# Router beside the actor in one operand, logits turned by the choices' product, all scores turned in one matmul, the second half's tokens turned one tile later

## The edit

The router's weights stand beside the actor's in one operand (50 columns of the actor, padding to 64, 8 of the router), and one matmul for each half of the tokens gives both. The 8 rows of logits are copied by VectorE beside the hidden values, and the choices' weights have an identity for them, so that the eight choice matmuls turn the logits too. All eight tiles of scores are turned in one matmul and evicted in one copy instead of eight and two. The second half's tokens are turned behind tile 1 instead of tile 0, and their high and low parts and copies stand behind the work of tile 1 on ScalarE and VectorE. Gelu stands at tile 2 and Exp at tile 4; largest values and the first part of the counts at tile 3, ranks and the rest at tile 4, scores at tile 5. V_SCORES, the tile at which the scores are turned, goes from 4 to 7, and V_WIDE, the first tile with a scaling, from 9 to 11. Five small loads become three.

```diff
@@ -71,6 +71,9 @@
 LABEL = 1.0 / 1024
 TIE = 1e-30
 ACTOR_PAD = 64
+HEADS = ACTOR_PAD + EXPERTS
+CHOICE_WIDTH = 16
+HEAD_BANKS = [6, 5]
 PART_BANK = 7
 SUM_BANKS = [4, 5]
 SCALED_RING = 3
@@ -82,7 +85,7 @@
 DOWN_BANKS = [4, 5, 6]
 WIDE_RING = 3
 UNITS = HALVES * EXPERTS
-V_SCORES, V_WIDE = 4, 9
+V_SCORES, V_WIDE = 7, 11
 SCALE_FIRST = (0, UNITS - 3)
 MIX = -1
 ORDER = [[0, 0, 1, 1, 2, 2, 3, 3, 4, 4, 5, 5, 6, 6, 7, MIX, 7, MIX, MIX, MIX, MIX],
@@ -222,10 +225,9 @@
         gu_lo = sb("gu_lo", [P, W_TILES, 2, P], F32R)
         dn_lo = sb("dn_lo", [P, W_TILES, DIM], F32R)
         table_junk = sb("table_junk", [P, 1])
-        wr = sb("wr", [P, EXPERTS])
-        wa1 = sb("wa1", [P, ACTOR])
+        w_head = sb("w_head", [P, HEADS])
         ba1 = sb("ba1", [ACTOR, 1])
-        wa2 = sb("wa2", [ACTOR + 1, MAX_K])
+        w_pick = sb("w_pick", [HEADS, CHOICE_WIDTH])
         alignment = ExitStack()
@@ -285,7 +287,7 @@
         xT = sb("xT", [P, TILES * P])
         xT_hi = sb("xT_hi", [P, TILES * P], F32R)
         xT_lo = sb("xT_lo", [P, TILES * P], F32R)
-        actor = sb("actor", [ACTOR_PAD, TILES * P])
+        actor = sb("actor", [HEADS, TILES * P])
         logit = sb("logit", [P, TILES, EXPERTS])
         shifted = sb("shifted", [P, TILES, EXPERTS])
         prob = sb("prob", [P, TILES, EXPERTS])
@@ -299,7 +301,8 @@
         act = sb("act", [P, 2, HALF_TOKENS])
         act_hi = sb("act_hi", [P, ACT_RING, HALF_TOKENS], F32R)
         act_lo = sb("act_lo", [P, ACT_RING, HALF_TOKENS], F32R)
-        scoreT = sb("scoreT", [EXPERTS, TILES * P])
+        score = sb("score", [P, EXPERTS, TILES])
+        scoreT = sb("scoreT", [EXPERTS * TILES, P])
         score_wide = sb("score_wide", [P, WIDE_RING, HALF_TOKENS])
         score_mix = sb("score_mix", [P, MIXED, HALF_TOKENS])
         mix_sum = sb("mix_sum", [P, HALF_TOKENS])
@@ -471,8 +474,7 @@
             sp.dma_start(ctxb[:], ctx_blk).then_inc(ctxb_in, 16)
             sp.dma_start(gu_w[:], w_gu).then_inc(weights_in, 16)
             sp.dma_start(dn_w[:], w_down).then_inc(weights_in, 16)
-            for dst, src in ((wr[:], w_router), (wa1[:], w_a1), (ba1[:], b_a1), (wa2[0:ACTOR, :], w_a2),
-                             (wa2[ACTOR:ACTOR + 1, :], b_a2)):
+            for dst, src in ((w_head[:], w_heads), (ba1[:], b_a1), (w_pick[:], w_choice)):
                 sp.dma_start(dst, src).then_inc(router_in, 16)
             for group in range(GROUPS - 1):
@@ -504,8 +506,8 @@
                 for expert, first, end in mix_pieces(m):
                     sp.dma_start(score_mix[first:end, m, :], score_row(h, expert, end - first)).then_inc(mix_score_in[m], 16)
-            sp.wait_ge(scoreT_ready, HALVES)
-            sp.dma_start(bass.AP(score_dram.tensor, 0, [[TILES * P, EXPERTS], [1, TILES * P]]), scoreT[:]).then_inc(score_stored, 16)
+            sp.wait_ge(scoreT_ready, 1)
+            sp.dma_start(bass.AP(score_dram.tensor, 0, [[P, EXPERTS * TILES], [1, P]]), scoreT[:]).then_inc(score_stored, 16)
             sp.wait_ge(score_stored, 16)
             for v in range(V_LAST + 1):
                 for u in range(UNITS):
@@ -697,8 +699,6 @@
             roots(1)
             whole_tokens(0)
             nc.scalar.activation(table_junk[:], ones[:, 0:1], ACT.Silu).then_inc(act_step, 1)
-            high_tokens(1)
-            whole_tokens(1)
             def silu_tile(v):
                 sc.wait_ge(gu_psum, v + 1)
@@ -714,10 +714,8 @@
             for v in range(V_TOTAL + 1):
                 if v == V_SCORES + 1:
-                    for h in range(HALVES):
-                        sc.wait_ge(scoreT_psum, h + 1)
-                        nc.scalar.activation(scoreT[:, h * 512:(h + 1) * 512], bank[6 + h][0:EXPERTS, :], ACT.Copy)\
-                            .then_inc(scoreT_ready, 1)
+                    sc.wait_ge(scoreT_psum, 1)
+                    nc.scalar.activation(scoreT[:], bank[7][0:EXPERTS * TILES, 0:P], ACT.Copy).then_inc(scoreT_ready, 1)
                 for h in range(HALVES):
                     if v == v_mix(h):
                         sc.wait_ge(down_psum, tiles_of(h, MIX)[-1] + 1)
@@ -726,15 +724,21 @@
                         nc.scalar.activation(mix_sum[:], bank[7][:], ACT.Copy).then_inc(mix_ready, 1)
                 if v < V_TOTAL:
                     silu_tile(v)
-                if 1 <= v <= V_TOTAL:
+                if v == 1:
+                    high_tokens(1)
+                if 1 <= v <= V_TOTAL and v != 2:
                     high_part(v - 1)
                 if v == 1:
+                    high_part(1)
+                    whole_tokens(1)
+                if v == 2:
                     sc.wait_ge(actor_ones, 1)
                     for h in range(HALVES):
-                        sc.wait_ge(actor_psum, h + 1)
-                        sc.wait_ge(router_in, 80)
-                        nc.scalar.activation(actor[0:ACTOR, h * 512:(h + 1) * 512], bank[4 + h][0:ACTOR, :], ACT.Gelu_apprx_tanh,
+                        sc.wait_ge(heads_psum, h + 1)
+                        sc.wait_ge(logits_kept, h + 1)
+                        nc.scalar.activation(actor[0:ACTOR, h * 512:(h + 1) * 512], bank[HEAD_BANKS[h]][0:ACTOR, :], ACT.Gelu_apprx_tanh,
                                              bias=ba1[:, 0:1]).then_inc(actor_ready, 1)
+                if v == 4:
                     sc.wait_ge(shifted_ready, 1)
                     nc.scalar.activation(prob[:], shifted[:], ACT.Exp).then_inc(exp_ready, 1)
             sc.wait_ge(result_ready, 3)
@@ -954,18 +958,23 @@
             normed_sum(tiles1)
             dve.wait_ge(xn2_ready, TILES)
             keep_sum(0)
-            low_tokens(1)
-            keep_sum(1)
             def wide(a, n):
                 return a.unsqueeze(2).to_broadcast([P, TILES, n])
             top, total_prob, inv, best, where, spare = tile1
+            chosen = bank[7][:, 0:TILES * CHOICE_WIDTH].rearrange("p (n e) -> p n e", n=TILES)
+            def keep_logits(h):
+                dve.wait_ge(heads_psum, h + 1)
+                nc.vector.tensor_copy(actor[ACTOR_PAD:HEADS, h * 512:(h + 1) * 512], bank[HEAD_BANKS[h]][ACTOR_PAD:HEADS, :]).then_inc(logits_kept, 1)
             def largest():
-                dve.wait_ge(router_psum, 1)
-                link(nc.vector.tensor_copy(logit[:], bank[6][:, 0:64].rearrange("p (n e) -> p n e", n=TILES)))
+                dve.wait_ge(choice_psum, 1)
+                link(nc.vector.tensor_copy(logit[:], chosen[:, :, MAX_K:MAX_K + EXPERTS]))
                 link(nc.vector.tensor_reduce(out=top[:], in_=logit[:], axis=AX.X, op=ALU.max))
                 nc.vector.tensor_tensor(out=shifted[:], in0=logit[:], in1=wide(top[:], EXPERTS), op=ALU.subtract)\
                     .then_inc(shifted_ready, 1)
@@ -981,10 +990,9 @@
                                              op=ALU.is_gt))
                 link(nc.vector.tensor_reduce(out=rank[:], in_=pair2[:], axis=AX.X, op=ALU.add))
-            def counts():
-                dve.wait_ge(choice_psum, 1)
-                link(nc.vector.tensor_scalar(choice[:], bank[7][:, 0:64].rearrange("p (n e) -> p n e", n=TILES)[:, :, 0:MAX_K],
+            def counts_first():
+                link(nc.vector.tensor_scalar(choice[:], chosen[:, :, 0:MAX_K],
                                              -30.0, 30.0, ALU.max, ALU.min))
                 link(nc.vector.tensor_reduce(out=best[:], in_=choice[:], axis=AX.X, op=ALU.max))
                 link(nc.vector.tensor_tensor(out=first[:], in0=choice[:], in1=wide(best[:], MAX_K), op=ALU.is_equal))
@@ -992,6 +1000,8 @@
                 link(nc.vector.tensor_tensor(out=first[:], in0=first[:], in1=order, op=ALU.mult))
                 link(nc.vector.tensor_reduce(out=where[:], in_=first[:], axis=AX.X, op=ALU.max))
+            def counts_last():
                 link(nc.vector.tensor_tensor(out=rank[:], in0=rank[:], in1=wide(where[:], EXPERTS), op=ALU.add))
                 link(nc.vector.tensor_scalar(rank[:], rank[:], MAX_K + 1.0, tg[:, 1:2], ALU.is_lt, ALU.mult))
@@ -1001,7 +1011,7 @@
                 link(nc.vector.tensor_reduce(out=total_prob[:], in_=prob[:], axis=AX.X, op=ALU.add))
                 link(nc.vector.reciprocal(inv[:], total_prob[:]))
                 link(nc.vector.tensor_tensor(out=prob[:], in0=prob[:], in1=wide(inv[:], EXPERTS), op=ALU.mult))
-                nc.vector.tensor_tensor(out=prob[:], in0=prob[:], in1=rank[:], op=ALU.mult).then_inc(score_ready, 1)
+                nc.vector.tensor_tensor(out=score[:].rearrange("p e n -> p n e"), in0=prob[:], in1=rank[:], op=ALU.mult).then_inc(score_ready, 1)
             def product(v):
                 dve.wait_ge(silu_ready, v + 1)
@@ -1065,14 +1075,22 @@
                         scale(u)
                 if v < V_TOTAL:
                     product(v)
-                if 1 <= v <= V_TOTAL:
+                if v == 1:
+                    low_tokens(1)
+                    keep_sum(1)
+                    keep_logits(0)
```

(69 more changed lines are left out.)

## What the kernel has to compute

```
def _L0_ffn_ref(hidden_states, router_w, actor_w1, actor_b1, actor_w2, actor_b2, gate_w, up_w, down_w):
    B, S, H, E, I, MAX_K, A_HID = (2, 256, 128, 8, 336, 6, 50)
    probs = softmax(einsum('bsh,eh->bse', hidden_states, router_w))
    a_h = gelu(einsum('bsh,ah->bsa', hidden_states, actor_w1) + actor_b1)
    actor_logits = clip(einsum('bsa,ka->bsk', a_h, actor_w2) + actor_b2, -30.0, 30.0)
    sampled_k = argmax(actor_logits, axis=-1) + 1
    rank = argsort(argsort(-probs))
    scores = where(rank < sampled_k[..., None], probs, 0.0)
    for e in range(E):
        g = einsum('bsh,ih->bsi', hidden_states, gate_w[e])
        u = einsum('bsh,ih->bsi', hidden_states, up_w[e])
        y = einsum('bsi,hi->bsh', silu(g) * u, down_w[e])
        out = out + scores[..., e:e + 1] * y
    return out
x = x + tanh(g_xattn[0]) * align(ctx_1024, layernorm(x))
x = x + tanh(g_ffn[0]) * _L0_ffn_ref(layernorm(x), ...)
```

## The kernel as it stood

| what | value |
|---|---|
| time, median of 3 runs | 247.27 us (246.37 to 247.51) |
| the profiled execution's own time | 247.21 us |
| its span in the profile | 245.3 us |
| TensorE matmul busy over the span | 200.9 us (82%) |
| VectorE busy | 199.8 us (81%) |
| ScalarE busy | 124.2 us (51%) |
| TensorE busy from 136 to 162 us | 26.00 of 26.00 us |
| TensorE and VectorE busy from 162 to 175 us | 12.78 and 10.64 of 13.00 us |
| TensorE and VectorE busy from 190 to 215 us | 24.76 and 22.62 of 25.00 us |
| granted TensorE clock from 136 us to the end | 1.00 |
| chain that ended last, by engine | TensorE 48%, VectorE 38%, DMA 4%, issue 4%, ScalarE 2% |

### Profiler output for the unedited kernel

How to read it: one execution, slowest core, us unless ns; L and a number is a source line. 1 busy time by engine, 2 the same in 40 slices (tenths; PEclk the granted TensorE clock), 3 DMA queues, 4 the chain that set the end, 5 groups by cost and what they waited for, 6 DMA issues and landing times.

```text
span 245.3 us, 3366 instructions
## 1 busy us (share of the span) xinstructions
PE 200.9 (82%) x869; PEld 142.7 (58%) x869; DVE 199.8 (81%) x881; ACT 124.2 (51%) x227; POOL 33.9 (14%) x27
## 2 busy tenths in 40 slices
PE   7950476665678788935799999999998999999995
PEld 2640444453545456522357568787886778878884
DVE  3872788999999998897795778768899998999973
ACT  3250044657865644790066389655554664555640
POOL 8000000000000000006600010006442220222400
PEclk9995559988999999995589999999999999999999
DMA  6046669821111112000000000042474041411201
GB/s 220 0 127 123 96 239 372 300 80 39 60 55 42 58 42 70 16 0 1 3 0 0 0 0 3 7 128 70 165 203 123 13 116 47 128 43 43 79 9 43
DMA packets 13894, 19.38 MB, mean 79 GB/s; under 512 B 1828, under 2 KB 9508, under 8 KB 13620
## 3 DMA queue, kind: packets, MB, share of 16 engines
q1 hardware_dynamic: 13556, 18.51, 24.9%
q10 hardware_dynamic: 320, 0.67, 0.7%
HBM read 15.27 MB, written 3.83 MB: 78 GB/s over the span
## 4 chain that ended last, share of the span: by engine, by line
PE 48%; DVE 38%; DMA 4%; issue 4%; SPq 2%; ACT 2%; ACTq 0%; DVEq 0%; POOL 0%; POOLq 0%
DVE ring L828 10%; PE bank L1224 9%; PE bank L1226 9%; PE bank L1225 9%; DVE mring L823 7%; DVE mring L821 6%; PE bank L1095 5%; DMA Dk<-dist_dram 3%; DVE act_lo L1025 3%; DVE act L1011 2%; DVE lab L870 2%; DVE junk L882 2%; DVE DT L803 2%; SPq L466 2%; PE bank L1207 2%
## 5 line engine op out<-in xcount | busy, mean ns | idle before, releaser
L1133 PE MATMUL bank<-ring,c 128*128 128x256 f32 (+2 forms) x80 | 26.7, 418 | 30.8 <-DVE ring L828 30.8
L707 ACT ACTIVATE silu<-bank 128x512 f32<-128x512 f32 x42 | 25.0, 599 | 33.1 <-PE bank L1226 33.1
L828 DVE TENSOR_TENSOR_SCAN ring<-mring,Dk 128x33 f32<-128x33 f32 x142 | 32.2, 227 | 8.0 <-DMA Dk<-dist_dram 7.6
L1133 PEld LDWEIGHTS bank<-ring,c 128*128 128x128 f32 x80 | 14.5, 206 | 40.7 <-DVE ring L828 27.1
L603 ACT ACTIVATE K<-bank,c 128x256 f16<-128x256 f32 (+2 forms) x40 | 17.6, 510 | 40.6 <-PE bank L1134 40.6
L1011 DVE TENSOR_TENSOR act<-silu,bank 128x512 f32<-128x512 f32 x42 | 28.7, 685 | 10.2 <-ACT silu L707 7.9
L1025 DVE TENSOR_TENSOR act_lo<-act,act_hi 128x512 fp32r<-128x512 f32 x42 | 34.8, 829 | 0.3 <-ACT act_hi L713 0.3
L1224 PE MATMUL bank<-xT_hi,gu_hi 128*128 128x512 f32 x82 | 33.2, 405 | 0.8 <-DVE act L1016 0.8
L1226 PE MATMUL bank<-xT_hi,gu_lo 128*128 128x512 f32 x82 | 32.6, 398 | 0.0
L1225 PE MATMUL bank<-xT_lo,gu_hi 128*128 128x512 f32 x82 | 32.3, 394 | 0.0
L821 DVE TENSOR_TENSOR mring<-ring 128x32 f32<-128x32 f32 x142 | 27.4, 193 | 5.9
(11 more groups left out here) (185 smaller groups left out, 351.5 us busy)
## 6 DMA issues: line engine op xcount, KB each, us to landing
score_wide<-score_dram SPq DMA_DIRECT2D x16, 256.0 KB, 3.2
gu_w<-w_gu SPq DMA_DIRECT2D x1, 2688.0 KB, 11.4
sign_dram<-K SPq DMA_DIRECT2D x16, 128.0 KB, 1.7
dn_w<-w_down SPq DMA_DIRECT2D x1, 1344.0 KB, 14.9
score_mix<-score_dram SPq DMA_DIRECT2D x8, 160.0 KB, 3.2
dist_dram<-DT SPq DMA_DIRECT2D x4, 256.0 KB, 2.4
Dk<-dist_dram SPq DMA_DIRECT2D x8, 128.0 KB
masks<-sign_dram SPq DMA_DIRECT2D x15, 64.0 KB
```

The source lines that it names most:

```text
L707: nc.scalar.activation(silu[:, v % 2, :], bank[v % 2][:], ACT.Silu).then_inc(silu_ready, 1)
L828: nc.vector.tensor_tensor_scan(out=ring[:, u, :], data0=mring[:, u, :], data1=Dk[:, :, t], initial=FAR, op0=ALU.min, op1=ALU.add)\
L1133: mm(dst, ident, left, start=True, stop=False)
```

## Expected

TensorE was taken to bound the early expert stage without pausing. It sheds 3.4 us, about 2.4 us come back through pauses and one more scaling, leaving 1.0 us gained: 246.2 us predicted, range 244.3 to 248.1.

## On the chip

The edit saved 0.73% of the run time.

The changed kernel takes 245.75 us (median of 20 runs, 244.66 to 248.52) against 247.64 us for the kernel before beside it (20 runs): a ratio of 0.9927, 95% interval 0.9909 to 0.9944, so 0.7% faster. Two of the 20 runs of the changed kernel fell in the slower of its two states; the ratio leaves them out, the median does not (without them it is 245.53 us). The prediction was 246.2 us.

What follows compares the result with a forecast made beforehand.

Steps and rivals of the forecast that it cites:

- the later scalings: First scalings two tiles later: about one more 0.68 us scaling falls into the stretch where VectorE is the bound.
- the merge: Early expert stage: actor and router take one 0.99 us pass per half instead of two, 1.98 us off the path.
- the score turn: Expert stage: one turn of all scores, near 0.11 us, replaces eight of 0.87 us, 0.76 us less.
- The later turn: Second half's four turns, behind the second tile, take 0.44 us instead of 1.08 us, 0.64 us less.
- The pauses: Early expert stage: some 0.6 us at the second head pass, another 0.8 to 1.2 us around tiles six and seven.
- The way to the other side: After the eleventh tile: late scores hold VectorE, banks and down projections, ending near 248.8 us; chance of slower 0.17.
- the named pauses: Some 0.6 us for the second half's turned-token copy, and 0.8 to 1.2 us around the sixth and seventh tile.

## Looking back

### Why the prediction was right

The change made the kernel 0.7% faster, 245.75 against 247.64 us, and the prediction of 246.2 us with a range of 244.3 to 248.1 held it. The gain lies in the expert stage, counted in the profiles from its first gate matmul to the four matmuls that bring x1 into the last sum: 96.20 us instead of 97.69, 1.49 us less. The main cause: TensorE was the bound without a pause in the first tiles of this stage, and the change takes 3.7 us of matmuls and waits off it there. About 2.2 us of that come back, 1.4 as new pauses of TensorE and the rest behind the later scalings. Each part below was tried by itself, and is given by what it is worth in the stage's length:

| part | measured, us |
|---|---|
| second half turned one tile later (undone alone) | -1.08 |
| all scores turned at once (undone alone; done alone) | -0.81; -0.76 |
| router's passes merged into the actor's, in the new order (put back alone) | -0.68 |
| first scaling two tiles later (done alone on the kernel before) | +0.97 |
| sum | -1.60 or -1.55 |
| the change whole | -1.49 |

Two parts are missing from this list: the new places of Gelu, Exp, choices, ranks and counts, and the copies of the logits, were never run without the merge. That the four others add up so closely is therefore no proof that those are worth nothing.

Point by point:

- The prediction said that whatever the router, actor and turning matmuls no longer take comes off the path directly. True for the score turn: 0.76 us predicted, 0.76 us with that alone in the kernel before. Not true for the merge. It sheds 2.2 us of TensorE (1.98 predicted), but with the eight router matmuls put back into the changed kernel, 1.8 us of TensorE's time, the stage grew by 0.68 us only, and with the merge alone in the kernel before the time rose from 247.11 to 253.19 us. The prediction counted the shed time as gained and named the waits apart from it; the sum came out, but the two are one thing. Merged, the logits come only through a copy, Gelu and the choices, so that this part of the stage is no longer TensorE's: before, every piece of the chain that ended last from 137 to 165 us was a TensorE matmul; after, none from 138.5 to 158.8 us is.
- The later turn was put down at 0.64 us, the difference of 1.08 and 0.44 us. The turns did shrink from 1.09 to 0.44 us, but with the turn and its copies alone put back the stage grew by 1.08 us: the first Silu then stands behind the second half's copies, the first product comes 2 us later, and TensorE waits 0.54 us for that Silu. This term was too small by 0.4 us.
- The pauses. Some 0.6 us ahead of the second half's router and actor matmul was 0.25 us. The 0.8 to 1.2 us around the sixth and seventh tile was 0.60 us, in the eighth tile's up matmuls, which wait for the sixth tile's product behind ranks and counts. The two that were named came to 0.85 us against 1.4 to 1.8. A third, of 0.54 us ahead of the choices, for Gelu, was not named; only with it is the sum 1.4 us, and that this meets the low end of the prediction is luck.
- The later scalings: 0.68 us predicted, 0.97 us measured with that constant alone changed in the kernel before, and about 0.9 us between the tenth tile and tile 18 of the changed kernel (a lead of 2.3 us falls to 1.4 us). The reason given was one more scaling in a stretch in which VectorE is the bound. One more does fall there, seven instead of six between the products of tile 9 and tile 18, but VectorE is busy 18.70 us there instead of 19.15 and idle 3.1 us instead of 1.7, while TensorE is busy 21.30 of 21.82 us (20.63 of 20.85 before). From tile 13 on VectorE was nearly full before (11.64 of 11.98 us) and has room now (12.15 of 14.38, TensorE 14.24). So the traces speak for TensorE, with the down projections that now stand later; no run tells the two apart.
- The way to the other side, late scores that hold up VectorE and end near 248.8 us, did not come: scores and scalings cost what is said above, and the stage's later part keeps its lead.
- The predicted gain was 1.0 us (3.4 shed, 2.4 back), the stage gave 1.49 us (3.7 and 2.2). By the parts: the merge less the named pauses was put at about 0.4 us (1.98 less 0.6 and 1.0) and was worth 0.7, the later turn was worth 0.4 us more than its term, and the later scalings cost 0.3 us more than theirs. Faster by over 0.5% had the chance of 0.42. The two medians differ by 1.89 us. The 0.4 us between are within the interval (about 1.4 to 2.3 us); whether the first part of the kernel gains anything from the fewer small loads stays open, as its end wandered over 2.6 us between eight profiles, of one kernel each.

The Trainium skill, "ScalarE: Activation LUTs", section "What ACT_TABLE_LOAD costs", gives about 1283 ns for the load and a drain of about 1380 ns more for every switch. The load agrees: 1.28 us here. The drain was not seen here: after the change Gelu ends at 149.17 us, the load starts at 149.19 and Silu at 150.48 us.

### What to carry to other kernels

Work taken from the bounding engine is a gain only as long as the result still comes when the others want it: the same merge cost 6.1 us (4.9 us of them in the stage) where its longer chain of copy, Gelu and choices stood in front of the next tiles, and was worth 0.7 us once the steps of that chain were spread over the tiles behind. Work on the bound path that nothing else waits for (eight turns of scores made one) is worth its full time: 0.76 us in the kernel before and 0.81 in the changed one. And where a first stage wanders by more than the effect, measure the stage in the trace from its own first instruction: there terms of 0.7 us could be seen tile by tile, where 10 timed runs left each part open to 0.7 us and more either way.

### What the runs showed of the hardware

- With the merge alone in the kernel before, TensorE had a pause of 3.62 us. Behind it the granted clock was 0.64 over 5 us and 0.73 over the next 6, that is in part at 1.2 instead of 2.4 GHz, and matmuls of 512 columns started 0.43 instead of 0.23 us apart. The Trainium skill, "TensorE: Matmul & The Clock Gate", section "Wait — 56ns, not 53.3ns?", has 426.7 and 215.7 ns from start to start for 512 columns at the two levels; the slow level agrees, and at the fast one this kernel's 0.23 us is a little more. The pauses of 0.25 to 0.60 us in the changed kernel left the clock at 1.00.
- A plain fp32 matmul of 512 columns (router and actor in one, the changed kernel) is listed as two pieces, and the next matmul starts 0.45 us behind it. But the matmul after that starts late, 0.64 us instead of 0.23 behind, so the fp32 matmul takes 0.86 us in all, almost four times one of the three matmuls of high and low parts of the same width (0.23 us). What is listed for one instruction is to be checked against the starts behind it.
